# Row maxima of attention scores reduced two banks at a time

### Which function is being tuned?

```python
scores = jnp.einsum('bhqd,bhkd->bhqk', q, k) * SCALE
attn = jax.nn.softmax(scores, axis=-1)
out = jnp.einsum('bhqk,bhkd->bhqd', attn, v)
...
x = x + _L0_attn_ref(_layernorm(x, axis=-1), ...)
h = silu(einsum('bsh,hi->bsi', xn, w_gate)) * einsum('bsh,hi->bsi', xn, w_up)
x = x + einsum('bsi,ih->bsh', sparsify_2to4(h), w_down)
```

### Which lines change?

The two banks of maxima become one tensor of two banks. TensorE issues the products of units i and i + 1 directly behind each other at the place of the even unit, after one wait, and signals once, after the second. VectorE reduces both banks with one instruction at the place of the odd unit and signals once. The counts that others wait for are halved. The products, their operands and the values are the same.

```diff
--- before.py
+++ after.py
@@ -161,7 +161,10 @@
         wins_up = sb("wins_up", 174, [2, L], BF16)
         y = [sb(f"y{c}", at, [TT, D]) for c, at in enumerate((152, 160, 184, 176))]
 
-        banks = [ctx.enter_context(nc.psum_tensor(f"bank{i}", [P, 512], F32)) for i in range(8)]
+        banks = [ctx.enter_context(nc.psum_tensor(f"bank{i}", [P, 512], F32)) for i in range(2)]
+        max_banks = ctx.enter_context(nc.psum_tensor("max_banks", [P, 2, 512], F32))
+        banks += [max_banks[:, i, :] for i in range(2)]
+        banks += [ctx.enter_context(nc.psum_tensor(f"bank{i}", [P, 512], F32)) for i in range(4, 8)]
         ps_s, ps_m, ps_pj, ps_o, ps_x = banks[0:2], banks[2:4], banks[4:6], banks[6], banks[7]
         ps_lora = [[banks[i] for i in of] for of in ((0, 1, 2, 0), (3, 6, 7, 3), (6, 7, 0, 1), (4, 5, 4, 5))]
         ps_gate0 = [banks[i] for i in (2, 3, 4, 5)]
@@ -421,7 +424,7 @@
             def gate0(j, k):
                 if k == 0:
                     if j < 2:
-                        pe.wait_ge(m_done, UNITS * NG)
+                        pe.wait_ge(m_done, UNITS // 2 * NG)
                     else:
 
                         wait_free(pe, (("up", 3), ("up", 2))[j - 2])
@@ -464,20 +467,25 @@
                                  held[0:STACK + 1, 0, j, :], start=True, stop=True).then_inc(s_ready, 1)
 
             def maxima(n, i):
+
                 j, t = i // TT, i % TT
                 at = UNITS * n + i
-                if at >= 2:
-                    pe.wait_ge(m_done, at - 1)
+                if at >= 2 and i % 2 == 0:
+                    pe.wait_ge(m_done, at // 2)
                 if n == 0 and t == 0:
                     pe.wait_ge(head_loaded[j], 48)
                 elif n and i == 0:
                     pe.wait_ge(stack_loaded[n % RING], stack_count(n))
                 held = stacks[n % RING]
-                nc.tensor.matmul(ps_m[i % 2][:], held[0:STACK, 0, j, t * P:(t + 1) * P], held[0:STACK, 1, j, :],
-                                 start=True, stop=True).then_inc(m_ready, 1)
+                mm = nc.tensor.matmul(ps_m[i % 2][:], held[0:STACK, 0, j, t * P:(t + 1) * P], held[0:STACK, 1, j, :],
+                                      start=True, stop=True)
+                if i % 2:
+                    mm.then_inc(m_ready, 1)
+                else:
+                    maxima(n, i + 1)
 
             def transpose_max(n):
-                pe.wait_ge(m_done, UNITS * (n + 1))
+                pe.wait_ge(m_done, UNITS // 2 * (n + 1))
                 if n >= 2:
                     pe.wait_ge(recip_done, 4 * (n - 1))
                 elif n:
@@ -535,7 +543,8 @@
                 for c in range(KT):
                     project_q(("qk"[m], 1), c)
             for i in range(UNITS):
-                maxima(0, i)
+                if i % 2 == 0:
+                    maxima(0, i)
                 if 2 <= i < 14:
                     if i == 2:
                         pe.wait_ge(w_lo_done[2], KT)
@@ -543,7 +552,8 @@
             pe.wait_ge(lora_done[2], KT)
             pe.wait_ge(consts_ready, 3 + RING)
             for i in range(AHEAD):
-                maxima(1, i)
+                if i % 2 == 0:
+                    maxima(1, i)
                 if i == 1:
                     transpose_max(0)
                 if i < KT:
@@ -554,7 +564,7 @@
                 for u in range(UNITS):
                     scores(n, u)
                     ahead, i = maxima_at(n, u)
-                    if ahead < NG:
+                    if ahead < NG and i % 2 == 0:
                         maxima(ahead, i)
                     if u % GH == 0 and (n or u):
                         weigh(*((n, u // GH - 1) if u else (n - 1, KK - 1)))
@@ -998,8 +1008,10 @@
                                                      ALU.add, ALU.subtract), key)
 
             def reduce(n, i):
-                dve.wait_ge(m_ready, UNITS * n + i + 1)
-                nc.vector.tensor_reduce(neg_max[:, n % 2, i:i + 1], ps_m[i % 2][:], AX.X, ALU.max, negate=True)\
+                if i % 2:
+                    return
+                dve.wait_ge(m_ready, UNITS // 2 * n + i // 2 + 1)
+                nc.vector.tensor_reduce(neg_max[:, n % 2, i:i + 2], max_banks[:], AX.X, ALU.max, negate=True)\
                     .then_inc(m_done, 1)
 
             def add_lora(m, c):
```

### What did one profiled run look like?

The page is one execution under the profiler, slowest core; times in us unless marked ns, Lnnn a source line. Parts: engine busy times, 40 slices in busy tenths (PEclk is TensorE's granted clock), DMA queues, the critical chain, the costliest instruction groups (busy, mean ns, idle before and its releaser), DMA issues.

```text
span 1009.1 us, 12038 instructions
## 1 busy us (share of the span) xinstructions
PE 971.1 (96%) x4400; PEld 705.2 (70%) x4400; DVE 659.4 (65%) x947; ACT 357.0 (35%) x573; POOL 308.9 (31%) x239
## 2 busy tenths in 40 slices
PE   4999999999999999799999999999999999999997
PEld 2675466556666666456778788888888888888886
DVE  4478788878786878685676665456555655467435
ACT  2235455544554555464322231312322123221120
POOL 4226556766676667867010000000000000000000
PEclk9999899999999999899999999999999999999999
DMA  6363322343234334620020210100201002010012
GB/s 229 74 157 95 74 56 69 82 120 89 68 82 128 86 69 103 186 84 16 28 105 1 79 48 0 42 1 21 63 1 42 1 1 84 0 43 5 38 42 84
DMA packets 27289, 65.41 MB, mean 65 GB/s; under 512 B 4768, under 2 KB 5024, under 8 KB 25440
## 3 DMA queue, kind: packets, MB, share of 16 engines
q1 hardware_dynamic: 26592, 64.25, 22.4%
q10 hardware_dynamic: 640, 0.39, 0.1%
HBM read 31.99 MB, written 7.34 MB: 39 GB/s over the span
## 4 chain that ended last, share of the span: by engine, by line
PE 93%; DVE 2%; DMA 2%; issue 1%; ACT 1%; ACTq 0%
PE bank L348 24%; PE bank L349 23%; PE bank L350 23%; PE bank L496 7%; PE bank L463 6%; PE bank L476 6%; PE bank L446 2%; PE bank L509 2%; PE bank L452 2%; DMA stack<-row_max 1%; DMA lora_raw<-lora_in 1%; DVE neg_max L1002 1%; DVE xnT_lo L988 0%; DVE recip L1026 0%; DVE xn2T_lo L988 0%
## 5 line engine op out<-in xcount | busy, mean ns | idle before, releaser
L1002 DVE TENSOR_REDUCE neg_max<-bank 128x1 f32<-128x512 f32 x256 | 171.7, 676 | 84.1 <-PE bank L476 84.0
L850 ACT ACTIVATE probs<-bank 128x512 f32<-128x512 f32 x256 | 152.5, 598 | 190.6 <-PE bank L463 183.7
L735 POOL TENSOR_TENSOR p_sum<-p_sum,probs 128x512 f32<-128x512 f32 x128 | 173.6, 1379 | 18.0 <-ACT probs L850 16.8
L348 PE MATMUL bank<-xn2T_hi,gu_hi 128*128 128x512 f32 x384 | 149.7, 390 | 0.0
L350 PE MATMUL bank<-xn2T_hi,gu_lo 128*128 128x512 f32 x384 | 149.4, 389 | 0.0
L349 PE MATMUL bank<-xn2T_lo,gu_hi 128*128 128x512 f32 x384 | 149.4, 389 | 0.0
L1158 DVE TENSOR_TENSOR h<-bank,silu 128x512 f32<-128x512 f32 x60 | 41.1, 688 | 154.5 <-PE bank L350 154.3
L735 POOL TENSOR_TENSOR p_sum<-probs 128x512 f32<-128x512 f32 x64 | 83.4, 1321 | 131.8 <-ACT probs L850 131.8
L463 PE MATMUL bank<-stack 97*128 97x512 f32 x256 | 106.4, 416 | 8.2 <-DMA stack<-row_max 8.2
L348 PE MATMUL bank<-dn_hi,hT_hi 128*128 128x512 f32 x256 | 100.6, 393 | 4.1 <-DVE y L1166 2.1
L476 PE MATMUL bank<-stack 96*128 96x512 f32 x256 | 103.2, 405 | 1.2 <-DVE neg_max L1002 1.2
(11 more groups left out here) (110 smaller groups left out, 1565.2 us busy)
## 6 DMA issues: line engine op xcount, KB each, us to landing
stack<-qk_parts SPq DMA_DIRECT2D x192, 128.0 KB, 2.3
gu_raw<-w_gu_in SPq DMA_DIRECT2D x16, 512.0 KB, 3.6
x_in<-x_in SPq DMA_DIRECT2D x8, 512.0 KB, 4.6
x_res<-x_in SPq DMA_DIRECT2D x16, 256.0 KB, 3.0
dn_raw<-w_down_in SPq DMA_DIRECT2D x4, 1024.0 KB, 4.9
x_dram<-x_res SPq DMA_DIRECT2D x12, 256.0 KB, 2.1
x_in<-x_dram SPq DMA_DIRECT2D x6, 512.0 KB, 4.6
y<-x_dram SPq DMA_DIRECT2D x3, 1024.0 KB, 7.1
```

Source lines behind the costliest of these rows:

```text
L348: nc.tensor.matmul(dst, a_hi, b_hi, start=first, stop=False)
L735: nc.gpsimd.tensor_tensor(p_sum[:, j, :], a, probs[:, kt % 2, j, :], ALU.add)\
L850: nc.scalar.activation(probs[:, kt % 2, j, :], ps_s[u % 2][:], ACT.Exp, scale=SCALE)\
L1002: nc.vector.tensor_reduce(neg_max[:, n % 2, i:i + 1], ps_m[i % 2][:], AX.X, ALU.max, negate=True)\
```

### How long did it take before?

| | before |
|---|---|
| timed runs, median (lowest to highest) | 1012.0 us (1009.63 to 1012.5) |
| the profiled execution's own time | 1010.9 us |
| its span in the profile | 1009.1 us |
| mean granted TensorE clock | 0.988 |
| TensorE matmul busy | 971.1 us (96%) |
| VectorE busy | 659.4 us (65%) |
| ScalarE busy | 357.0 us (35%) |
| GpSimd busy | 308.9 us (31%) |

### What did the forecast say?

The prediction took TensorE to set attention's pace, busy 99.19 of 100 us. It summed -2.5 + 4 + 1 to about +2 us on 1012.0 and predicted 1013.5 us, range 1006 to 1021.

### Faster or slower?

Change in run time: +1.7%.

The changed kernel took 1028.47 us (median of four runs, 1026.14 to 1032.16), the kernel before 1011.33 us beside it: a ratio of 1.0174, 95% interval 1.0138 to 1.021. The profiled execution took 1032.16 us, the slowest of the four, with a span of 1030.4 us and a mean granted clock of 0.983; it is 21.3 us longer than the profiled one of the kernel before, so its trace holds somewhat more than the 17 us between the medians.

What follows compares the result with a forecast made beforehand.

Steps and rivals of the forecast that it cites:

- The merged reduction takes 1.24 us and VectorE saves 14 us: Attention, VectorE: one reduction over both banks takes about 1.24 us; 128 times 0.11 us saved, some 14 us.
- Nearly all of this is off the path: Attention: VectorE's saving hardly shortens the kernel; only 2 to 3 us of TensorE's waits on VectorE come back.
- The 7.4 us in 300 us: Attention: TensorE's waits on VectorE, 2.0 us for the maxima and 5.4 us for the normalised input's split.
- The two banks come free together: Light units: spare time falls from 1.1 to 0.45 us of 2.32; two places in each of 16 groups cost 3 to 5 us.
- The first group's maxima add 1 us: First group: its maxima come close behind each other, so the common release of both banks adds about 1 us.
- The terms, -2.5, 4 and 1: Whole kernel: VectorE waits regained, banks released together, and first group's maxima, summed to about +2 us on 1012.0.
- It ends clearly slower if VectorE is late at most pairs: Slow case: 0.4 us at half of 128 pairs is 26 us; a third of that held likelier, giving 1020 us.
- the term for VectorE, -2.5 us: Attention: the share of TensorE's waits on VectorE expected back from fewer, merged reductions, 2 to 3 us.

### Why was the prediction wrong: the place in VectorE's list, not the banks?

**Main cause.** The diff puts the merged reduction at the place of the even unit of each pair in VectorE's list, ahead of short instructions that TensorE needs soon. VectorE works its list in order, so it stands idle until the second product of the pair is done (2.29 us in one place of the trace, with the input of the next instruction already written), reduces for 1.23 us, and only then does a 0.68 us split or addition for which a transpose or a product with v is waiting. TensorE's waits for such short instructions between 80 and 470 us rose from 3.6 to 14.3 us. Moving the merged reduction one unit later in the list, and nothing else, took the kernel from 1.0174 to 1.0003 of the kernel before (1010.65 beside 1011.29 us). Putting the short instructions ahead of it only in the second of each sequence's four groups left 1.0031.

The traces of the eight kernels, one of each (waits are those of TensorE's matmuls from 80 to 470 us; the last column of waits has all of them, also those on other engines and on transfers):

| kernel | for short VectorE instructions | for the maxima | all waits | ratio to before |
|---|---|---|---|---|
| before, short instructions first in the second groups | 1.9 us | none listed | 8.6 us | 0.9922 |
| before | 3.6 us | none listed | 13.9 us | 1 |
| changed, merged reduction one place later | 0.6 us | 10.3 us | 14.1 us | 1.0003 |
| changed, short instructions first in the second groups, first group one at a time | 4.2 us | 2.9 us | 11.3 us | 1.0029 |
| changed, short instructions first in the second groups | 4.0 us | 2.8 us | 12.0 us | 1.0031 |
| changed, a reduction and count for each bank | 11.5 us | 0.4 us | 21.7 us | 1.0156 |
| changed | 14.3 us | 2.8 us | 24.4 us | 1.0174 |
| changed, first group one at a time | 15.2 us | 2.9 us | 26.5 us | 1.0214 |

The three slow kernels are those with over 10 us of waits for short instructions. Among the others the first column does not decide: the kernel with the reduction one place later has the least of these waits and pays with 10.3 us for the maxima. Its 1.0003 is thus a balance and not the loss undone piece by piece. It gains 5.6 us in the third group, where the change had cost nothing (30.2 us in both kernels), and 3 us in the second groups over the kernel before, and loses about as much to the maxima.

The span of the changed kernel's profiled execution is 21.3 us longer than that of the kernel before. Waits from 80 to 470 us are 10.5 us of it. TensorE's clock is another part: a mean granted clock of 0.983 over 1030.4 us against 0.988 over 1009.1 us is an estimated 5 us more at the lower level. The rest was not divided up. By the Trainium skill, page "TensorE: Matmul & The Clock Gate", section "Loop structure matters more than you think", a loop with a long wait for a DMA before every matmul makes TensorE run cold, that is at the lower clock. The runs here have single waits only, and they do not agree with each other: matmuls ran at the lower clock after a wait of 1.52 us, and at the full one after a wait of 1.77 us. Why the clock fell where it did stays open.

Point by point:

- *The merged reduction takes 1.24 us and VectorE saves 14 us.* Right: 1.22 us, and 171.7 - 155.7 = 16 us saved. From 676 ns for 512 columns and 1216 ns for 1024, 540 ns are for the added columns and 136 ns are fixed. The Trainium skill, page "Perfetto Trace Analysis", section "Optimizing Scalar/DVE Operations", says that grouping can improve throughput where the engine is saturated. Here it was not: VectorE had 80 us of work in 100, and the 16 us bought nothing.
- *Nearly all of this is off the path, with 2 to 3 us regained from waits on VectorE.* The first half is right. The second has the wrong sign: waits for other VectorE instructions rose by 10.7 us. The step priced VectorE by how much it has to do and never asked what stands behind the reduction in its list and who is waiting for that. The 7.4 us in 300 us from which it took its gain was also no lost time: it was idle time of weight loads, most of it under running matmuls. The matmuls themselves waited on VectorE for 1.5 us in that stretch, and for the maxima not at all.
- *The two banks come free together, 0.45 us to spare in a light unit, 3 to 5 us in all.* The timing is right to 0.02 us (1.88 of 2.31 us in the trace), and the size about right: waits for the maxima are 5.8 us in the whole kernel, 1.2 before. It is a real cost, but not the main one: with a reduction and a release for each bank the kernel still took 1024.98 us, 1.0156 of the kernel before.
- *The first group's maxima add 1 us.* Too small at its place: from their first product to their transpose it took 18.3 us instead of 15.1 (a pair took 2.05 us instead of 2 x 0.93). But the whole kernel did not get faster when that group went one at a time again: 1031.15 us, 1.0214 of the kernel before.
- *The terms, -2.5, 4 and 1, are summed to about +2 us.* They make +2.5, which gives 1014.5 us and not 1013.5; beside a miss of 15 us this does not matter.
- *It ends clearly slower if VectorE is late at most pairs, 1020 us.* This came closest, but it named the release of the banks and not the list, and the measured 1028.47 us lies outside the range of 1006 to 1021.

**The step that failed** is the term for VectorE, -2.5 us. The forecast took the merged reduction to be off TensorE's path and put at nothing what it does to the instructions behind it in VectorE's list; the runs show 10.7 us more of waits there, and about 17 us that come and go with the reduction's place. A misreading of the change may have led to it: the merged reduction was described as standing at the odd unit's place, while the diff returns on odd units and so puts it at the even one. The kernel with the reduction at the odd place was then measured, at 1010.65 us. That the forecast of 1013.5 us is close to it is luck: that kernel waits 10.3 us for the maxima, where the forecast had 3 to 5, and gains as much in places that the forecast did not have.

By the Trainium skill, page "PSUM — Partial Sum Buffer", section "Engine vs sequencer instructions", the queues of ScalarE, VectorE and GpSimd are strictly first in, first out. The trace agrees in the place described: a split whose input was written at 202.65 us did not pass a reduction that waited 2.29 us for its product, and began at 207.01 us.

### What carries over to other kernels?

A merged instruction waits for its last input and is placed once, so everything behind it in an in-order list waits for both. Before merging, go through the consumer's list: which short instruction now stands behind the merged one, and which engine on the critical path waits for it? Place the merged instruction where its inputs are ready, with what others need soon ahead of it; here one place in the list was worth 17 us, and the merge itself, on an engine that was not the bottleneck, nothing. The same question asked of the unmerged kernel gave 7.6 us. And when reading waits, take those of the matmuls: a weight load's idle time can lie wholly under matmuls that run.

### What did the runs show of the hardware that was not expected?

- A reduction that spans two neighbouring PSUM banks took 1216 ns for 1024 columns, against 676 ns for 512 in one bank, 540 ns more. VectorE's instructions on SBUF in the same trace show the same distance (1223 ns for 1024 columns, 684 ns for 512), so there is no sign of a price for the second bank.
- Waiting can cost more than the wait, but does not always. In the changed kernel, after a wait of 1.52 us for the first group's last pair, matmuls of 512 columns started 0.43 us apart (62.26 and 62.69 us) instead of 0.23 us, the lower of the clock's two levels. After a wait of 1.77 us before 100.34 us the granted clock stayed at 1.00 up to 120 us. In the kernel with the merged reduction one place later, a wait of 1.43 us lies in the stretch from 180 to 200 us, whose granted clock is 1.00. And in the kernel before, waits of only 1.0 and 0.9 us lie in a stretch of 30.2 us with a granted clock of 0.83. What decides was not settled.
